# Second attention: eight maximum units among the scores instead of twelve, products with the values four score units behind, one normalised-input buffer

## What was changed

The ring of probabilities gets six buffers instead of five, and the product with the values of a pair of score units follows four units behind (`LAG`) instead of two. To make room, the normalised transposed input `w_xnT` has one buffer instead of two. The list of steps is changed: eight maximum units are merged among the score units instead of twelve, and the other eight are put between the steps of the tail; the second half of the q projection goes ahead of the last two maximum units, of `xn`, `mtr` and `fc`, where it was the last step before.

```diff
--- before.py
+++ after.py
@@ -572,7 +572,7 @@
     HI, LO, PRODS = slice(0, 2 * HD), slice(2 * HD, 3 * HD), 3 * HD
     TOP = PRODS + 2
     ALL = TOP + 2
-    PAIRS_G, UNITS, RING, LAG = GROUPS // 2, 16, 5, 2
+    PAIRS_G, UNITS, RING, LAG = GROUPS // 2, 16, 6, 4
     COLS = 4 * KBLK
     QK = 2 * KT
     QLAND = 2 * 3 * REP * 16
@@ -587,7 +587,7 @@
     ve = sb("w_ve", [P, BT])
     rstd = sb("w_rstd", [P, BT])
     xn = sb("w_xn", [P, BT, DM])
-    xnT = [sb(f"w_xnT{i}", [P, KT, SEQ]) for i in range(2)]
+    xnT = sb("w_xnT", [P, KT, SEQ])
     q_hi, q_lo = (sb("w_q_" + n, [P, PAIRS_G, SEQ], F32R) for n in ("hi", "lo"))
     k_hi, k_lo = (sb("w_k_" + n, [P, BLOCKS, 2, KBLK], F32R) for n in ("hi", "lo"))
     v_tok = [sb(f"w_v_tok{i}", [P, BLOCKS, GROUPS, SLOT]) for i in range(2)]
@@ -632,10 +632,10 @@
         return out
 
     maxima, outs, norm = steps("p1", range(UNITS), 1), steps("otr", range(BT), 0), steps("norm", range(3), 3)
-    order = steps("gather", [0], 3) + merge(units(range(UNITS)) + steps("pv", [UNITS // 2 - 1], 0), maxima[:12]) \
-        + norm[:1] + steps("q", [0], 2) + maxima[12:13] + norm[1:2] + outs[:1] + maxima[13:14] + outs[1:] + norm[2:] \
-        + maxima[14:] + steps("kv", [0], 2) + steps("mtr", [0], 1) + steps("otr2", [0], 0) + steps("xn", [0], 3) \
-        + steps("fc", [0], 0) + steps("q", [1], 2)
+    order = steps("gather", [0], 3) + merge(units(range(UNITS)) + steps("pv", range(UNITS // 2 - 2, UNITS // 2), 0), maxima[:8]) \
+        + norm[:1] + steps("q", [0], 2) + maxima[8:9] + norm[1:2] + outs[:1] + maxima[9:10] + outs[1:] + norm[2:] \
+        + maxima[10:11] + steps("kv", [0], 2) + maxima[11:12] + steps("otr2", [0], 0) + maxima[12:14] + steps("q", [1], 2) \
+        + maxima[14:] + steps("xn", [0], 3) + steps("mtr", [0], 1) + steps("fc", [0], 0)
     jobs = Jobs(SLOTS, ("xn", "q", "kv", "p1", "mtr", "s", "otr", "otr2", "fc"), order, BATCH, work.count[0:SLOTS])
 
     def rounds(eng, step):
@@ -862,7 +862,7 @@
                 if what == "xn":
                     j = ("xn", n)
                     act.wait_ge(full[jobs.slot(j)], jobs.before(b, j) + 1)
-                    nc.scalar.activation(xnT[par][:, :, :].rearrange("p k (t q) -> p t k q", t=BT),
+                    nc.scalar.activation(xnT[:, :, :].rearrange("p k (t q) -> p t k q", t=BT),
                                          banks(*j).rearrange("p t (k q) -> p t k q", k=KT), ACT.Copy).then_inc(done[jobs.slot(j)], 1)
                 if what == "q":
                     j = ("q", n)
@@ -931,7 +931,7 @@
                     free(("q", n), outs=[("xn", 0)])
                     for e in range(2):
                         for k in range(QK):
-                            rhs = ctxT[:, k, :] if k < KT else xnT[par][:, k - KT, :]
+                            rhs = ctxT[:, k, :] if k < KT else xnT[:, k - KT, :]
                             op = nc.tensor.matmul(banks("q", n)[:, 0, e * SEQ:e * SEQ + SEQ], wq[:, k, 2 * n + e, :],
                                                   rhs, start=(k == 0), stop=(k == QK - 1))
                     op.then_inc(full[jobs.slot(("q", n))], 1)
@@ -941,11 +941,11 @@
                     free(("kv", n))
                     for kb in range(BLOCKS):
                         for k in range(KT):
-                            for i, lhs in enumerate((ctxT, xnT[par])):
+                            for i, lhs in enumerate((ctxT, xnT)):
                                 nc.tensor.matmul(banks("kv", n)[i * KBLK:i * KBLK + KBLK, 1, kb * P:kb * P + P],
                                                  lhs[:, k, kb * KBLK:kb * KBLK + KBLK], wv[:, i, k, :],
                                                  start=(k == 0), stop=(k == KT - 1))
-                    for i, rhs in enumerate((ctxT, xnT[par])):
+                    for i, rhs in enumerate((ctxT, xnT)):
                         for k in range(KT):
                             op = nc.tensor.matmul(banks("kv", n)[:, 0, i * SEQ:i * SEQ + SEQ], wk[:, i, k, :], rhs[:, k, :],
                                                   start=(k == 0), stop=(k == KT - 1))
```

## The computation

```python
x = x + jnp.tanh(g_xattn[1]) * _L1_xattn_ref(_layernorm(x), ctx_2048, Wq, Wk, Wv, Wsk, Wsv, Wo)

def _L1_xattn_ref(hidden_states, ssm_states, Wq, Wk, Wv, Wsk, Wsv, Wo):
    q = _heads(jnp.concatenate([ssm_states, hidden_states], axis=-1) @ Wq, H)
    k, v = _heads(hidden_states @ Wk, HK), _heads(hidden_states @ Wv, HK)
    ssm_k, ssm_v = _heads(ssm_states @ Wsk, HK), _heads(ssm_states @ Wsv, HK)
    kcat = jnp.concatenate([rep(ssm_k), rep(k)], axis=2)
    vcat = jnp.concatenate([rep(ssm_v), rep(v)], axis=2)
    scores = jnp.einsum('bhqd,bhkd->bhqk', q, kcat) / np.sqrt(D)
    scores = jnp.where(mask, scores + bias, -jnp.inf)   # window of 64 keys, slopes by distance
    o = jnp.einsum('bhqk,bhkd->bhqd', jax.nn.softmax(scores, axis=-1), vcat)
    return o.transpose(0, 2, 1, 3).reshape(B, T, HID) @ Wo
```

## Where the time went without the edit

| what | value |
|---|---|
| median of 3 runs | 1764.81 us (1760.58 to 1772.89) |
| profiled execution, its own time | 1766.38 us |
| its span | 1764.6 us |
| PE busy | 1400.6 us, 79% |
| DVE busy | 863.7 us, 49% |
| ACT busy | 681.6 us, 39% |
| granted TensorE clock, mean | 0.894 |

### One profiled run, no edit

The page is one execution under the profiler, slowest core; times in us unless marked ns, Lnnn a source line. Parts: engine busy times, 40 slices in busy tenths (PEclk is TensorE's granted clock), DMA queues, the critical chain, the costliest instruction groups (busy, mean ns, idle before and its releaser), DMA issues. The chain is left out here.

```text
span 1764.6 us, 23090 instructions
## 1 busy us (share of the span) xinstructions
PE 1400.6 (79%) x8945; PEld 918.1 (52%) x8966; DVE 863.7 (49%) x1319; ACT 681.6 (39%) x780; POOL 205.1 (12%) x178
## 2 busy tenths in 40 slices
PE   3488888888644999999467898999899883788975
PEld 3444444543444888888255566556566431333432
DVE  2455556554252344443315444444543514878873
ACT  1054554435312343433000422422331434787783
POOL 0000001000005222320120100100100001212200
PEclk8699999998855999999777999999999896889887
DMA  6332334421314544551362332342233104000000
GB/s 174 97 83 63 67 76 82 83 46 51 124 48 150 172 146 163 179 186 67 127 140 38 78 73 43 69 75 53 58 54 52 20 1 150 0 25 12 12 24 24
DMA packets 103309, 140.48 MB, mean 80 GB/s; under 512 B 63029, under 2 KB 67941, under 8 KB 99385
## 3 DMA queue, kind: packets, MB, share of 16 engines
q1 hardware_dynamic: 96938, 120.34, 26.3%
q0 software_dynamic: 5760, 18.88, 3.7%
q10 hardware_dynamic: 528, 0.09, 0.0%
HBM read 80.32 MB, written 23.07 MB: 59 GB/s over the span
## 5 line engine op out<-in xcount | busy, mean ns | idle before, releaser
L827 DVE TENSOR_REDUCE w_neg_max<-ps 128x4 f32<-128x1024 f32 x128 | 155.1, 1222 | 106.6 <-PE ps L973 106.4
L375 DVE TENSOR_REDUCE c_neg_max<-ps 128x4 f32<-128x1024 f32 x128 | 155.4, 1223 | 50.6 <-PE ps L509 50.0
L896 ACT ACTIVATE w_probs<-ps 128x1024 f32<-128x1024 f32 (+1 forms) x128 | 112.6, 919 | 87.9 <-PE ps L994 85.5
L447 ACT ACTIVATE c_probs<-ps 128x1024 f32<-128x1024 f32 x128 | 124.7, 1035 | 39.1 <-PE ps L527 39.0
L968 PE MATMUL ps<-w_kT,w_qT 50*128 50x256 f32 x512 | 71.7, 364 | 49.3 <-DVE w_neg_max L827 18.9
L509 PE MATMUL ps<-c_kT,c_qT 48*128 48x256 f32 x512 | 63.7, 338 | 54.9 <-DVE c_neg_max L375 39.1
L509 PEld LDWEIGHTS ps<-c_kT,c_qT 48*128 48x128 f32 x512 | 41.6, 201 | 106.1 <-DVE c_neg_max L375 52.4
L968 PEld LDWEIGHTS ps<-w_kT,w_qT 50*128 50x128 f32 x512 | 45.3, 208 | 81.4 <-issue 35.9
L873 ACT ACTIVATE w_q_hi<-ps 128x512 fp32r<-128x512 f32 x16 | 9.6, 598 | 179.9 <-PE ps L935 179.9
L1939 PE MATMUL ps<-f_w,f_xqT 128*128 128x512 bf16 x246 | 75.8, 460 | 1.5 <-issue 1.2
L538 PE MATMUL ps<-c_probs,c_v_tok 128*32 128x512 f32 x512 | 73.9, 652 | 2.3 <-ACT c_probs L447 2.3
(11 more groups left out here) (285 smaller groups left out, 2855.4 us busy)
## 6 DMA issues: line engine op xcount, KB each, us to landing
m_wgu<-in_m_wgu SPq DMA_DIRECT2D x8, 1408.0 KB, 6.1
y_d<-m_y SPq DMA_DIRECT2D x8, 1280.0 KB, 6.3
c_qT<-c_q_hi SPq DMA_DIRECT2D x64, 128.0 KB, 4.6
c_w_raw<-in_f_w SPq DMA_DIRECT2D x8, 1024.0 KB, 6.8
m_w_raw<-in_f_w SPq DMA_DIRECT2D x8, 1024.0 KB, 6.8
w_qT<-w_q_hi SPq DMA_DIRECT2D x256, 32.0 KB, 2.1
m_wd<-in_m_wd SPq DMA_DIRECT2D x8, 768.0 KB, 6.7
c_ctxT<-in_ctxT SPq DMA_DIRECT2D x8, 512.0 KB, 3.8
```

Source lines behind the costliest of these rows:

```text
L375: nc.vector.tensor_reduce(neg_max[:, t, :, 2 * ip:2 * ip + 2, gi], banks(*j).rearrange("p r (i k) -> p r i k", i=2), AX.X, ALU.max, negate ...
L447: nc.scalar.activation(probs[:, n % RING, :, :], banks(*j), ACT.Exp).then_inc(done[jobs.slot(j)], 1)
L827: nc.vector.tensor_reduce(neg_max[:, :, a, gi, qb:qb + 2], banks(*j)[:, :, 0:2 * COLS].rearrange("p r (e k) -> p r e k", e=2), AX.X, ALU.m ...
L896: nc.scalar.activation(probs[:, n % RING, :, 0:cols], banks(*j)[:, :, 0:cols], ACT.Exp).then_inc(done[jobs.slot(j)], 1)
```

## Measured

Run time went up by 4.6%.

The changed kernel takes 1844.5 us (median of 4 runs, 1840.7 to 1850.3) against 1762.7 us before: ratio 1.046, 95% interval 1.0433 to 1.0487. It is 82 us slower by the medians, 78 us by the spans of the two traces. The prediction said 1822 us, 1790 to 1850.

The account below looks back on a forecast made before the run. The prediction took TensorE as the busiest engine in the second attention's rounds. 84 us of waiting, less 28 us of gain, plus a few for the clock, made net 58 us slower: 1822 us, range 1790 to 1850.

Parts of the forecast that it names:

- The main cause: Before a round's first score unit, TensorE stands 12 us while maximum copies queue behind the q1 copies: 84 us, seven rounds.
- The queue's time: On SyncE's queue behind q1: 17.5 us to issue the 24 q1 copies and the ctxT load, about 0.64 us each.
- The landing: Behind the issues of the four maximum copies: about 1.6 us to land, until the first score unit is released.
- The gain: Score part 7 us shorter, tail 3 us longer by four more maximum units: 4 us a round, some 28 in seven.
- The clock behind the wait: After the long gap before the first score unit, the clock falls: a few us added in all.

## Review

### Why the prediction was right, and where its terms were off

The change reorders the steps of a round in the second attention: q1, the second half of the q projection, goes ahead of the last maximum units and of `mtr`, the transpose of the row maxima; eight instead of twelve maximum units stand among the score units; and the products with the values follow later. It made the kernel slower by 82 us, 1762.7 to 1844.5 us (78 us between the spans of the two traces).

- **The main cause, as predicted.** SyncE's queue follows the same list of steps. The q1 move put its 24 copies and the load of the context ahead of the four copies of the maxima, for which the first score unit of the next round waits. TensorE then stood 13.6 us in a round of 77.0 us, where a round took 65.3 us before. With nothing but the queue's order put back, the changed kernel took 1749.7 us, 95 us less. With the maximum copies moved behind the q1 copies on the queue and nothing else changed, the kernel before took 1904.6 us (one run), instead of the 1767.5 us that it took beside these runs. The waits for the maxima grew by 85.6 us in all, against 84 forecast (12 us in seven rounds). That closeness is in part luck, as the next two points show.
- **The queue's time was a little over-sized.** The prediction named about 0.64 us for each of the 24 copies and took 17.5 us with the load, both from the trace of before. The two do not fit: the stretch that gave 17.5 us held a batch of eight copies that took 6.5 us, where its other batch of eight took 5.2. Measured after the change: 16.1 us, of which the 24 copies of 32 KB held the queue 15.4 us (1205.81 to 1221.23), 0.64 us each, while one of them lands 2.1 us after its issue (median). The Trainium skill, "DMA: Bandwidth & Descriptors", section "Issuing engines are not separate DMA queues", says that spreading DMAs over engines saves only the sequencer's time for starting them, "which is usually small relative to the DMA itself". For one copy here it is 0.64 us beside 2.1, and for the urgent copies behind the 24 it adds up to seven times a landing.
- **The landing was under-sized.** The prediction took 1.6 us from the last issue, out of a place where no load stood ahead. In the round shown it was 5.0 us, with the DMA engines 0.84 busy at 284 GB/s shortly before, and over the seven rounds 1.6 to 5.1. The long ones, 3.3 to 5.1 us, came where GpSimd's gathers (1 MB) were issued within 5 us of the 512 KB load of the context that stands right ahead of the maximum copies. With the load alone so near it took 2.4 and 2.6 us, and 2.3 to 2.8 in the kernel before with the maximum copies moved behind the load. With neither, in the last round, it took 1.6. In the round shown the longer landing and the shorter queue time make 13.6 us of the forecast 12. Over seven rounds the added wait came out at 12.2 us on average, since the first (18.1 us, with 6.0 there before) and the last (8.1 us) differ from the rest.
- **The gain was near its size.** The prediction gave 7 us to the score part and took 3 back for the four maximum units moved to the tail: 4 us a round, 28 in all. In the round shown the score part shortened by 6.4 us, or 8.3 without the clock of the next point, and the tail lengthened by 4.6. That is 3.7 us before the clock is charged. The tail holds a wait of 1.4 us that was not counted: the transpose of the maxima stands close behind the last two maximum units and waits for VectorE's reductions of 1.22 us each.
- **The clock behind the wait was the term most under-sized.** It was put at "a few" us in all, 2 in the sum. After the gap of the round shown the granted clock was 0.56 on average from 1229.3 to 1233.6, mostly the lower of the two levels (1.2 GHz), and 1.00 after that. That is 1.9 us lost, estimated as the length of the stretch times what the clock lacked of 1.00. Behind the other six waits it was 0.54 to 0.59 over 4.5 to 7.6 us, 2.0 to 3.2 us lost each. The estimate for all seven is 18 us. The Trainium skill, "TensorE: Matmul & The Clock Gate", section "Part 1: The HAM clock gate", says that the default state is throttled and activity releases it; the trace agrees, with 0.50 while nothing ran and 1.00 once TensorE had worked again for some us. The kernel before had a smaller loss of this sort: behind a wait of 2.3 us before the ninth maximum unit the clock was 0.57 from 1196 to 1200, some 1.7 us. That loss went away with its wait and is part of the gain.

The sum: forecast were 84 us of wait less 28 of gain and 2 for the clock, 58 us. Measured by the spans are 85.6 us of wait and 78.0 us in all, so gain and clock together gave back 7.6 us; with some 18 us for the clock the gain comes to about 26. By the medians the loss is 82 us. The direction and the mechanism held, and the time lay near the upper end of the range mainly because the clock cost some 18 us where 2 were taken.

The rest of the change is good for 1%: without the new order on the queue it takes 0.9898 of the time before (0.9876 to 0.9921). Of the two ideas in it, the distance of the products was worth 0.1 us a round (62.81 to 62.72 us at full clock). With the distance back at two the median was 8 us higher, 1758.0 against 1749.7, but two rounds with a fall of the clock account for 3.4 us of that in its trace, and whether they belong to the distance is open. What remains is the even order, with the wait on the q1 spread gone (the ring of six and the single input buffer were in every one of these kernels and were not tested apart). A good part of its worth is the clock. The five full rounds of the kernel before took 66.96, 63.49, 65.27, 65.19 and 63.48 us, at mean granted clocks of 0.95, 1.00, 0.97, 0.97 and 1.00, and with the queue's order put back they took 62.72, 62.79, 62.72, 62.71 and 62.14, all at 1.00. So where the clock had not fallen before, a round gained 0.7 and 1.3 us, and elsewhere 2.5 to 4.2.

The place of q1 matters too: with q1 at the end for all engines, and the input transposes behind it, the time was 1764.8 us, no different from before. The transpose of the maxima then waited 2.7 us, and the output product behind it took 8.7 us at a reduced clock instead of 7.1. These were the largest differences in its trace, but no run separates them from the smaller ones.

### What to carry to other kernels

When one list of steps drives every engine, a step moved for TensorE's sake also moves on the DMA queue: count the copies that each step issues, at the price per issue that the trace shows, and see which short, urgent copy now stands behind a long batch. The urgent copies can keep their place in a list of the queue's own, which here turned a loss of 82 us into a gain of 1%. A wait of TensorE on a step that sits close behind its producer is paid twice if the clock falls behind it, 2.7 and then 1.6 us in one case here, so other work between the two is worth trying.

### What the runs showed of the hardware

The copies of the maxima took 2.1 us from issue to landing (median) when they went out several us after the last copy ahead of them, as with the queue's order put back, and 3.6 to 4.3 us (medians of the two halves) right behind the copies of k in the kernel before. From the end of the last issue to the released score unit it was 1.6 us with no load ahead, 2.3 to 2.8 us right behind a 512 KB load, and 3.3 to 5.1 us where the load and 1 MB of gathers from GpSimd's queue were issued within 5 us of each other. The last step is read from rounds that differ in this, and no run moved the gathers alone.

The granted clock fell behind a wait of 2.3 us (0.57 over the next 4 us) and behind one of 2.7 us (0.66 over the next 5 us), and in the case of 2.7 us this made the output product 1.6 us longer. A wait of 1.4 us went either way: with the queue's order put back the clock stayed at 1.00 behind it in round after round, and with the products two units behind as well it fell behind two of them (0.57 and 0.58 over 4 us) and stayed at 1.00 behind the next, of the same 1.36 us. So the length of the wait alone did not decide it.
